# Relative attention on one core: the sums below the diagonal as a 64th bucket, summed by GpSimd and VectorE, and a new order of the steps of a unit

## The chip, the cores and the metric

One core of a Trainium2 chip runs the whole program. The time is the device time in microseconds (us), the median of three runs. TensorE (PE) does matrix products and transposes, ScalarE (ACT) and VectorE (DVE) do elementwise work and reductions, GpSimd (POOL) does elementwise work too, and SyncE (SP) issues the DMAs.

## The reference

Four layers on x of shape (8, 512, 256): relative attention (stage a), a mixture of experts (f), windowed attention (b), and the mixture again (g). The change is in stage a alone. There, with 16 heads of 16 channels:

```python
rp = clip(j - i, -31, 31) + 31                      # bucket of (query i, key j): 63 of them
attn = q @ k.T + (q @ k_table)[i, rp] + (k*scale @ q_table)[j, rp]   # per head
attn = softmax(attn)
out = attn @ v
S = segment_sum(attn over keys, by rp)              # (heads, queries, 63)
out = out + S @ v_table
```

In S the two end buckets collect all keys further than 31 away, below (j < i) and above; the 61 in between hold one key each.

## The kernel before

**Units and tiles.** Stage a walks over 8 batches b and 4 groups g of 4 heads: 32 units. A unit has 4 tiles t of 128 queries. The softmax of a tile takes three engines in a chain: PE `scores` (L2141) into `ps_s`, DVE `maximum` (two halves: add the band of biases `win`, L2543, and take the row maximum, L2544), ACT `exp` (two halves of two heads, L2259) into `prob`. PE's `scores` of the next tile overwrite `ps_s`, so they wait for all four `exp` of this one (`hold(pe, exped, HG * n)`).

**After the softmax.** A tile behind, PE turns `prob` head by head (`probs_T`, 16 a unit, L2108) into one of two banks `ps_p`; ACT (L2232) or DVE (L2524) copies each to `probT`. Two tiles behind, `values` (L2150) multiplies it with v into `ps_o`. The end buckets of `v_table` are folded into v by block of keys: blocks left of the tile's own use v plus the low end, the others v plus the high end. In the tile's own block the keys below the diagonal get the wrong end, which `lower` mends: GpSimd's `mask` (L2324) multiplies the block of `probT` with a triangle `upper`, and PE multiplies the result `below` with `v_step`, the difference of the two ends (L2157), into `ps_o`. The near buckets go through HBM: SP writes a skewable band of `prob` out (`prob_home`) and reads it back skewed as `bins` (`bins_home`), 64 columns a head of which column 0 has weight zero; PE turns them (`bins_T`, 2 a unit) and multiplies them with `bins_w` (`bins`, L2094), and DVE adds the result to `oT` (L2513).

**The other steps.** `q`, `k` and `v` are the projections of units to come, `g_pos`, `g_low`, `g_up`, `s_pos`, `s_neg` and `band` (L2065, L2115) build their bias band, `x_T`, `o_T`, `y`, `y_T` and `logits` belong to a batch's start and end and fall in one unit of four. All steps but the turned ones share one PSUM bank `ps_w`: each fill waits until the one before it is emptied.

**Order.** Three hand-written lists, `RELATIVE_ORDER` (PE), `RELATIVE_SCALAR_ORDER` (ACT) and `RELATIVE_VECTOR_ORDER` (DVE), fix the order of the steps of a unit on each engine. ("probs_T", 4 to 7) are the heads of this unit's tile 0, ("probs_T", 0 to 3) those of the last tile of the unit before. I call the stretch of PE's list from `scores` t to the next one section t.

Of the kernel before, what the change touches and what calls it, by code (L numbers as in the profile page):

```python
# [17 lines left out]
ALU = mybir.AluOpType  # L18
# [3 lines left out]
P = 128  # L22
# [7 lines left out]
HG = 4  # L30
# [942 lines left out]
def window_stage(nc, tag, const, x_d, wqT_d, wkT_d, wvT_d, woT_d, gamma_d, bias_d, y_d, post):  # L973
# [597 lines left out]
    ("scores", 0), ("o_T", 0), ("probs_T", 0), ("probs_T", 1), ("o_T", 1), ("y", 0), ("y_T", 0), ("values", 0), ("probs_T", 2), ("s_pos", 0), ("lower", 0), ("probs_T", 3), ("s_neg", 0),  # L1571
    ("scores", 1), ("band", 0), ("band", 1), ("probs_T", 4), ("probs_T", 5), ("g_pos", 0), ("values", 1), ("probs_T", 6), ("lower", 1), ("probs_T", 7), ("x_T", 0), ("y", 1), ("y_T", 1),
    ("bins_T", 0), ("bins_T", 1), ("v", 0), ("x_T", 1),
    ("scores", 2), ("probs_T", 8), ("probs_T", 9), ("values", 2), ("probs_T", 10), ("bins", 0), ("lower", 2), ("probs_T", 11), ("q", 0), ("out", 0), ("logits", 0),
    ("scores", 3), ("probs_T", 12), ("probs_T", 13), ("g_low", 0), ("values", 3), ("probs_T", 14), ("g_up", 0), ("lower", 3), ("probs_T", 15), ("k", 0),
]
RELATIVE_SCALAR_ORDER = [
    ("o_T", 0), ("probs_T", 0), ("probs_T", 1), ("o_T", 1), ("y_T", 0), ("exp", 0), ("exp", 1), ("probs_T", 2),
    ("band", 0), ("band", 1), ("probs_T", 4), ("probs_T", 5), ("g_pos", 0), ("exp", 2), ("exp", 3), ("x_T", 0), ("y_T", 1), ("bins_T", 0), ("bins_T", 1), ("x_T", 1), ("x", 0),
    ("probs_T", 8), ("probs_T", 9), ("exp", 4), ("exp", 5), ("probs_T", 10),  # L1580
    ("q", 0), ("probs_T", 12), ("probs_T", 13), ("g_low", 0), ("exp", 6), ("exp", 7), ("gate_exp", 0), ("probs_T", 14), ("k", 0),
]
# [26 lines left out]
def has_step(b, g, kind, k):  # L1609

    if kind == "v" and g % 2 or g != ROUND_AT.get(kind, g):
        return False
    if not isinstance(b, int):
        return True
    u = NG * b + g
    if kind in OF_NEXT:
        return b + 1 < B
    if kind in OF_LAST:
        return b >= 1
    if kind in LEAD:  # L1620
        return 0 <= u + LEAD[kind] < NG * B
    lag = {"probs_T": 1, "mask": 1, "values": 2, "lower": 2, "home": 1}.get(kind)
# [10 lines left out]
PAST_STEPS = [("probs_T", h) for h in range(HG)] + [("values", 0), ("lower", 0), ("values", 1), ("lower", 1), ("bins_T", 0), ("bins_T", 1), ("bins", 0), ("out", 0),  # L1633
# [38 lines left out]
def relative_stage(nc, tag, const, x_d, wT_d, rows_d, table_d, base_d, bins_d, bins_base_d, vbase_d, scratch, proj_d, bias_d, gate_d, x1_d, xn_d, xnT_d, gates):  # L1672
# [21 lines left out]
    with ExitStack() as ctx:  # L1694
        s = Store(nc, ctx, tag)
        ident = s.sb("ident", [P, P])
        upper = s.sb("upper", [P, P])
# [6 lines left out]
        v_step = s.sb("v_step", [P, NG, HG, 32])  # L1704
# [106 lines left out]
        lowered = s.sem("lowered")  # L1811
# [4 lines left out]
        small_loads = ((upper, const["upper"]), (iota, const["iota"]), (number, const["token"]), (scale, const["row_scale"]),  # L1816
# [52 lines left out]
        def _(sp):  # L1869
# [85 lines left out]
            def bins_home(b, g, t):  # L1955
# [3 lines left out]
                skewed = bass.AP(src.tensor, src.offset, [[W4 + 1, P], [WIN, HG], [1, XB]])  # L1959
                sp.dma_start(bins[:, g % 2, t, :, :], skewed).then_inc(bins_in[t % 2], 16)  # L1960
# [67 lines left out]
        def _(pe):  # L2028
# [68 lines left out]
            def turn(kind, k, b, g):  # L2097
# [11 lines left out]
                elif kind == "band":  # L2109
                    pe.wait_ge(emptied, section(b, g, "s_neg") + 1)  # L2110
# [33 lines left out]
            def values(b, g, t):  # L2144
# [3 lines left out]
                for c in range(NT):  # L2148
                    for h in range(HG):
                        last = nc.tensor.matmul(ps_o[32 * h:32 * h + 32, t * P:(t + 1) * P], v[:, g, 0 if c < t else 1, c, h, :],  # L2150
                                                probT[:, t % 2, h, c * P:(c + 1) * P], start=(c == 0), stop=False, skip_group_check=True)
                last.then_inc(valued, 1)

            def lower(b, g, t):
                pe.wait_ge(masked, tile_number(b, g, t) + 1)
                for h in range(HG):
                    last = nc.tensor.matmul(ps_o[32 * h:32 * h + 32, t * P:(t + 1) * P], v_step[:, g, h, :], below[:, t % 2, h, :],  # L2157
                                            start=False, stop=True, skip_group_check=True)
                last.then_inc(lowered, 1)

            def unit(b, g):
                for kind, k in relative_steps(b, g, RELATIVE_ORDER):
# [4 lines left out]
                    elif kind == "lower":  # L2167
                        lower(*tile_before(b, g, k, 2))
# [30 lines left out]
        def _(act):  # L2199
# [23 lines left out]
            def turned(kind, k, b, g):  # L2223
# [60 lines left out]
            split_x(0)  # L2284
# [10 lines left out]
            for h in range(HG - 1):  # L2295
                turned("probs_T", HG * (NT - 1) + h, B - 1, NG - 1)
# [8 lines left out]
        def _(pool):  # L2305
# [13 lines left out]
            def mask(b, g, t):  # L2319
                n = tile_number(b, g, t)  # L2320
                wait_copied(pool, b, g, "probs_T", range(HG * t, HG * t + HG))
                if not (isinstance(n, int) and n < 2):
                    pool.wait_ge(lowered, n - 1)
                nc.gpsimd.tensor_tensor(below[:, t % 2, :, :], probT[:, t % 2, :, t * P:(t + 1) * P],  # L2324
                                        upper[:, :].unsqueeze(1).to_broadcast([P, HG, P]), ALU.mult).then_inc(masked, 1)

            def unit(b, g):
                for t in range(NT):
                    if t == 1 and has_step(b, g, "band", 0):
                        b1, g1 = unit_after(b, g, 1)  # L2330
# [35 lines left out]
        def _(dve):  # L2366
            ch = Chain(dve, chain)

            def split_x(b):
                for c in range(KC):  # L2370
                    dve.wait_ge(x_high, KC * b + c + 1)
                    rest_of(nc, xs[1][:, c, :], xT[:, c, :], xs[0][:, c, :]).then_inc(x_split, 1)
# [43 lines left out]
            nc.vector.memset(v_step[:, :, :, :], 0.0)  # L2416
# [17 lines left out]
            for h in range(HG):  # L2434
                ch.mark(nc.vector.tensor_tensor(v_step[:, :, h, 0:AD], vbase[:, 0, :].rearrange("p (g h d) -> p g h d", g=NG, h=HG)[:, :, h, :],
# [313 lines left out]
```

## Time and profile before

| | |
|---|---|
| time, median of 3 runs | 3787.42 us (3783.01 to 3792.72) |
| span of the profiled execution | 3794.8 us |
| stage a in full swing, 32 units | 95 to 1205 us: 1110 us, 34.7 us a unit |
| PE busy in it | 1059.4 us |
| VectorE busy in it | 750.4 us |
| ScalarE busy in it | 686.0 us |
| GpSimd busy in it | 276.9 us |
| granted TensorE clock in it | 0.98 |

The profile gives no time of its own for the profiled execution beside its span of 3794.8 us, which runs from the first to the last instruction; it is 7.4 us above the median of the runs. The trace names, for each instruction, how long its engine sat idle before it and which instruction ended that. An engine's idle time is of interest only where PE waits for it.

### The profile page before, as it was taken

The numbers are of one execution on the slowest core, as the hardware profiler recorded it, in microseconds if no ns is written. First come the engines' busy times: TensorE is split into PE (matmuls) and PEld (weight loads), VectorE is DVE, ScalarE is ACT, GpSimd is POOL, SyncE is SP. The second block draws the span as 40 slices with busy tenths as digits, with TensorE's granted clock in tenths as the row PEclk, the third lists the DMA queues.
The fourth block names the chain that finished last, engine by engine and source line by source line (L and its number), as shares of the span: only waits on it lengthen the run. The fifth ranks groups of instructions, "written<-read, shape, count | busy, mean of one in ns | idle before, by whom it ended". The sixth has DMA issues, their size and how long they took to land. (4 is left out here: it accounts for less than half of the span.)

```text
span 3794.8 us, 92024 instructions
## 1 busy us (share of the span) xinstructions
PE 3512.8 (93%) x32996; PEld 2689.0 (71%) x32996; DVE 2414.5 (64%) x5317; ACT 1809.0 (48%) x3730; POOL 1208.3 (32%) x1135
## 2 busy tenths in 40 slices
PE   6999999999998889999995999999999798999998
PEld 3666666666665678888884777667767687888887
DVE  3676766766665666676653666666666576666664
ACT  1665665666664334444442555545545333444443
POOL 0222222222222262332421433333334344233332
PEclk9999999999999899999997999999999899999999
DMA  4565565565563324443422000000000213343441
GB/s 156 162 174 162 163 179 161 159 182 159 162 174 116 131 73 137 120 117 104 125 63 80 17 21 20 20 18 18 21 18 19 95 67 112 111 122 105 116 120 30
DMA packets 348611, 389.79 MB, mean 103 GB/s; under 512 B 155313, under 2 KB 292145, under 8 KB 334769
## 3 DMA queue, kind: packets, MB, share of 16 engines
q1 hardware_dynamic: 323634, 350.92, 30.0%
q0 software_dynamic: 24576, 33.57, 5.1%
q8 instruction: 246, 4.03, 0.5%
q14 instruction: 155, 1.27, 0.1%
HBM read 246.70 MB, written 137.69 MB: 101 GB/s over the span
## 5 line engine op out<-in xcount | busy, mean ns | idle before, releaser
L2324 POOL TENSOR_TENSOR a_below<-a_probT,a_upper 128x512 f32<-128x512 f32 x128 | 164.2, 1283 | 741.1 <-DVE a_probT L2524 549.8
L1420 POOL TENSOR_TENSOR b_prob<-b_prob,b_rinv 128x512 f32<-128x512 f32 (+1 forms) x256 | 237.8, 933 | 379.4 <-DVE b_rinv L1481 379.3
L2259 ACT ACTIVATE a_prob<-a_ps_s,a_low 128x512 f32<-128x512 f32 x512 | 318.3, 691 | 55.1 <-DVE a_low L2544 53.9
L2108 PE MATMUL a_ps_p<-a_ident,a_prob 128*128 128x128 f32 x2048 | 314.9, 287 | 13.2 <-ACT a_band L2236 9.0
L2544 DVE TENSOR_REDUCE a_low<-a_ps_s 128x2 f32<-128x1024 f32 x256 | 313.5, 1225 | 8.8
L1358 ACT ACTIVATE b_prob<-b_score,b_low 128x256 f32<-128x256 f32 (+1 forms) x512 | 241.6, 474 | 123.5 <-DVE b_low L1476 121.6
L2108 PEld LDWEIGHTS a_ps_p<-a_ident,a_prob 128*128 128x128 f32 x2048 | 221.7, 143 | 101.6 <-issue 75.3
L197 ACT ACTIVATE g_gelu<-g_ps_g 128x512 f32<-128x512 f32 x160 | 95.7, 598 | 380.9 <-PE g_ps_u L171 380.9
L197 ACT ACTIVATE f_gelu<-f_ps_g 128x512 f32<-128x512 f32 x160 | 95.7, 598 | 379.5 <-PE f_ps_u L171 379.5
L2232 ACT COPY a_probT<-a_ps_p 128x512 f32<-128x512 f32 x352 | 195.0, 590 | 170.6 <-PE a_ps_p L2108 170.0
L213 DVE TENSOR_TENSOR g_raw<-g_gelu,g_ps_u 128x512 f32<-128x512 f32 x160 | 110.0, 688 | 203.8 <-ACT g_gelu L197 191.5
L213 DVE TENSOR_TENSOR f_raw<-f_gelu,f_ps_u 128x512 f32<-128x512 f32 x160 | 110.0, 688 | 201.5 <-ACT f_gelu L197 189.9
L824 POOL DMA_INDIRECT x<-f_eo,f_index_scatter x64 | 120.6, 1885 | 367.4 <-DVE f_eo L905 352.8
L824 POOL DMA_INDIRECT out<-g_eo,g_index_scatter x64 | 119.7, 1870 | 368.5 <-DVE g_eo L905 353.9
L1476 DVE CUSTOM_DVE_ANT_0 b_score<-b_ps_s,b_bias 128x256 f32<-128x256 f32 (+1 forms) x512 | 178.2, 386 | 73.8 <-PE b_ps_s L1299 71.5
L2543 DVE TENSOR_TENSOR a_ps_s<-a_ps_s,a_win 128x320 f32<-128x320 f32 (+1 forms) x256 | 135.0, 527 | 135.3 <-PE a_ps_s L2141 130.2
L1485 DVE COPY b_probT<-b_ps_p 128x512 f32<-128x512 f32 (+1 forms) x256 | 155.5, 617 | 61.5 <-PE b_ps_p L1307 59.8
L186 PE MATMUL g_ps_d<-g_d_rest,g_h_high 128*128 128x256 f32 x640 | 182.0, 284 | 10.1 <-DVE g_eo L905 6.9
L186 PE MATMUL f_ps_d<-f_d_rest,f_h_high 128*128 128x256 f32 x640 | 181.9, 284 | 10.1 <-DVE f_eo L905 6.9
L186 PE MATMUL f_ps_d<-f_d_high,f_h_high 128*128 128x256 f32 x640 | 178.8, 279 | 0.0
L186 PE MATMUL g_ps_d<-g_d_high,g_h_high 128*128 128x256 f32 x640 | 178.8, 279 | 0.0
L186 PE MATMUL f_ps_d<-f_d_high,f_h_rest 128*128 128x256 f32 x640 | 178.7, 279 | 0.0
(409 smaller groups left out, 10237.9 us busy)
## 6 DMA issues: line engine op xcount, KB each, us to landing
a_win<-band SPq DMA_DIRECT2D x128, 384.0 KB, 5.1
prob<-a_prob SPq DMA_DIRECT2D x128, 384.0 KB, 3.9
shift<-a_gbias SPq DMA_DIRECT2D x64, 256.0 KB, 2.1
a_shifted<-shift SPq DMA_DIRECT2D x256, 64.0 KB, 2.1
a_bins<-prob SPq DMA_DIRECT2D x128, 128.0 KB, 3.7
f_gT<-in_WgT SPq DMA_DIRECT2D x16, 1024.0 KB
f_uT<-in_WuT SPq DMA_DIRECT2D x16, 1024.0 KB
f_dT<-in_WdT SPq DMA_DIRECT2D x16, 1024.0 KB, 4.8
```

The lines of the kernel that those rows point to most:

```text
L186: last = nc.tensor.matmul(ps_d[t // 2][:, t % 2, :], h[b][:, slot, t * P:(t + 1) * P], d[a][:, j, :], start=(j == 0 and t % 2 == 0 and (a, ...
L197: nc.scalar.activation(gelu[:, slot % 2, :], ps_g[slot % 2][:, :], ACT.Gelu).then_inc(gelu_ready, 1)
L213: nc.vector.tensor_tensor(raw[:, slot % 2, :], gelu[:, slot % 2, :], ps_u[slot % 2][:, :], ALU.mult).then_inc(h_ready, 1)
L824: nc.gpsimd.indirect_dma_start(rows_y, bass.IndirectOffsetOnAxis(mix.index[1][:, q, t:t + 1], 0), eo[:, q, t, :], None, bounds_check=B * T ...
L1358: nc.scalar.activation(prob[:, h % 8, lo * P:], score[:, h % 8, lo * P:], ACT.Exp, bias=low[:, h % 8:h % 8 + 1], scale=-1.0, accum_out=rsu ...
L1420: nc.gpsimd.tensor_tensor(part, part, by_row, ALU.mult).then_inc(divided, 1)
L1476: nc.vector.tensor_tensor_reduce(out=score[:, h % 8, lo * P:], in0=ps_s[k // 2 % 2][r][:, k % 2, lo * P:], in1=bias[:, h, lo * P:], scale= ...
L2108: last = nc.tensor.transpose(bank[:, c * P:(c + 1) * P], prob[:, t % 2, h, 32 + c * P:32 + (c + 1) * P], ident[:, :])
L2232: last = nc.scalar.copy(probT[:, t % 2, h, :], ps_p[i][:, :])
L2259: nc.scalar.activation(prob[:, t % 2, h, 32:32 + T], ps_s[pair][:, r, :], ACT.Exp, bias=low[:, h:h + 1]).then_inc(exped, 1)
L2324: nc.gpsimd.tensor_tensor(below[:, t % 2, :, :], probT[:, t % 2, :, t * P:(t + 1) * P], upper[:, :].unsqueeze(1).to_broadcast([P, HG, P]), ...
L2544: nc.vector.reduce_max(low[:, 2 * pair:2 * pair + 2], both[:, :, :], AX.X, negate=True).then_inc(maxed, 1)
```

## The change

The triangle moves to the other side of the transpose. GpSimd's `mask` now reads `prob` (as soon as the four `exp` of a tile are done) and multiplies it with `under`; DVE's new `under_sum` (step "below") adds the 128 columns of each head up into column 0 of `bins`, whose weights in `bins_w` are no longer set to zero. So `bins_T` and `bins` carry the correction, and the four matmuls of `lower` are gone. `bins_home` reads back 63 columns a head in place of 64. New waits: `exp` waits until the mask of two tiles before is done (it overwrites `prob`), `mask` until `under_sum` of two tiles before is done, `bins_T` for the sums of its two tiles. What waited for `lowered` now waits for `valued`. `split_x` (step "x") is done in two halves. The three lists are new.

```diff
 RELATIVE_ORDER = [
-    ("scores", 0), ("o_T", 0), ("probs_T", 0), ("probs_T", 1), ("o_T", 1), ("y", 0), ("y_T", 0), ("values", 0), ("probs_T", 2), ("s_pos", 0), ("lower", 0), ("probs_T", 3), ("s_neg", 0),
...
+    ("scores", 0), ("probs_T", 0), ("probs_T", 1), ("s_pos", 0), ("probs_T", 2), ("values", 0), ("y_T", 0), ("o_T", 0), ("y", 0), ("probs_T", 3),
+    ("probs_T", 4), ("s_neg", 0), ("bins_T", 0),
+    ("scores", 1), ("o_T", 1), ("band", 0), ("band", 1), ("g_pos", 0), ("probs_T", 5), ("values", 1), ("probs_T", 6), ("y_T", 1), ("v", 0),
+    ("bins_T", 1), ("x_T", 0), ("probs_T", 7),
...
-                skewed = bass.AP(src.tensor, src.offset, [[W4 + 1, P], [WIN, HG], [1, XB]])
-                sp.dma_start(bins[:, g % 2, t, :, :], skewed).then_inc(bins_in[t % 2], 16)
+                skewed = bass.AP(src.tensor, src.offset + 1, [[W4 + 1, P], [WIN, HG], [1, XB - 1]])
+                sp.dma_start(bins[:, g % 2, t, :, 1:XB], skewed).then_inc(bins_in[t % 2], 16)
...
                 elif kind == "band":
-                    pe.wait_ge(emptied, section(b, g, "s_neg") + 1)
+                    for kind_of in ("s_pos", "s_neg"):
+                        pe.wait_ge(emptied, section(b, g, kind_of) + 1)
...
                 elif kind == "bins_T":
                     for t in range(2):
                         pe.wait_ge(bins_in[t], 16 * (2 * u + k + 1))
+                    pe.wait_ge(belowed, NT * u + 2 * k + 2)
...
-            def lower(b, g, t):
-                pe.wait_ge(masked, tile_number(b, g, t) + 1)
-                for h in range(HG):
-                    last = nc.tensor.matmul(ps_o[32 * h:32 * h + 32, t * P:(t + 1) * P], v_step[:, g, h, :], below[:, t % 2, h, :],
-                                            start=False, stop=True, skip_group_check=True)
-                last.then_inc(lowered, 1)
...
                     act.wait_ge(prob_out[t % 2], 16 * (2 * (NG * b + g) + t // 2))
+                    act.wait_ge(masked, n - 1)
...
             def mask(b, g, t):
                 n = tile_number(b, g, t)
-                wait_copied(pool, b, g, "probs_T", range(HG * t, HG * t + HG))
+                hold(pool, exped, HG * n + HG, held)
                 if not (isinstance(n, int) and n < 2):
-                    pool.wait_ge(lowered, n - 1)
-                nc.gpsimd.tensor_tensor(below[:, t % 2, :, :], probT[:, t % 2, :, t * P:(t + 1) * P],
-                                        upper[:, :].unsqueeze(1).to_broadcast([P, HG, P]), ALU.mult).then_inc(masked, 1)
+                    pool.wait_ge(belowed, n - 1)
+                nc.gpsimd.tensor_tensor(below[:, t % 2, :, :], prob[:, t % 2, :, 32 + t * P:32 + (t + 1) * P],
+                                        under[:, :].unsqueeze(1).to_broadcast([P, HG, P]), ALU.mult).then_inc(masked, 1)
...
+            def under_sum(b, g, t):
+                dve.wait_ge(masked, tile_number(b, g, t) + 1)
+                nc.vector.reduce_sum(bins[:, g % 2, t, :, 0:1], below[:, t % 2, :, :], AX.X).then_inc(belowed, 1)
```

In the setup the building of `v_step` and the zeroing of two rows of `bins_w` are gone.

**PE, end of section 2** of a unit with none of the steps of a batch's end (L2150 is `values`, L2094 `bins`, L2157 `lower`, L2056 `q`, L2125 the turn of `oT` called `out`, L2108 `probs_T`, L2141 `scores`). Before:

```order
L2108 MATMUL a_ps_p<-a_ident,a_prob 128x128 x8
L2150 MATMUL a_ps_o<-a_probT,a_v 32x128 x16
L2108 MATMUL a_ps_p<-a_ident,a_prob 128x128 x4
L2094 MATMUL a_ps_w<-a_binsT,a_bins_w 64x512 x2
L2157 MATMUL a_ps_o<-a_below,a_v_step 32x128 x4
L2108 MATMUL a_ps_p<-a_ident,a_prob 128x128 x4
L2056 MATMUL a_ps_w<-a_x_high,a_w_rest 128x512
```

Now, the same section up to `scores` of tile 3 (L2097 is `bins`, L2155 `values`, L2130 `out`, L2068 `g_low`, L2146 `scores`):

```order
L2111 MATMUL a_ps_p<-a_ident,a_prob 128x128 x8
L2097 MATMUL a_ps_w<-a_binsT,a_bins_w 64x512 x2
L2155 MATMUL a_ps_o<-a_probT,a_v 32x128 x16
L2111 MATMUL a_ps_p<-a_ident,a_prob 128x128 x12
L2130 MATMUL a_ps_p<-a_ident,a_oT 128x128 x4
L2068 MATMUL a_ps_w<-a_k_low,a_tables 128x512
L2146 MATMUL a_ps_s<-a_k_low,a_q 32x384 x4
```

`bins` stands before `values`, and `q` (L2059 now) has gone to section 3, so that `values`, three `probs_T`, `out`, `g_low` and the scores lie between `bins` and the next steps that need `oT` or its bank.

**PE, the start of section 1**, behind the scores of tile 1 (L2115 is the two `band` turns). Before:

```order
L2141 MATMUL a_ps_s<-a_k_up,a_q 32x288 x4
L2115 MATMUL a_ps_p<-a_ident,a_summed 128x4x32 x8
L2108 MATMUL a_ps_p<-a_ident,a_prob 128x128 x8
L2065 MATMUL a_ps_w<-a_k_low,a_tables 128x512
L2150 MATMUL a_ps_o<-a_probT,a_v 32x128 x16
```

Now:

```order
L2146 MATMUL a_ps_s<-a_k_up,a_q 32x288 x4
L2119 MATMUL a_ps_p<-a_ident,a_summed 128x4x32 x8
L2068 MATMUL a_ps_w<-a_k_low,a_tables 128x512
L2111 MATMUL a_ps_p<-a_ident,a_prob 128x128 x4
L2155 MATMUL a_ps_o<-a_probT,a_v 32x128 x16
```

`g_pos` (L2065, L2068 now) has come between the `band` turns, which fill both banks `ps_p`, and the next turn into such a bank.

**VectorE, section 0 of a unit.** Before, behind both halves of the maximum of tile 0, up to the first half of tile 1 (L2543 and L2544 are `maximum`, L2509 `s_pos` and `s_neg`, L2524 a copy to `probT`):

```order
L2509 TENSOR_TENSOR a_summed<-a_ps_w,a_shifted 128x512
L2524 COPY a_probT<-a_ps_p 128x512
L2509 TENSOR_TENSOR a_summed<-a_ps_w,a_shifted 128x512
L2543 TENSOR_TENSOR a_ps_s<-a_ps_s,a_win 128x2x192
L2544 TENSOR_REDUCE a_low<-a_ps_s 128x2
```

Now, from the first half's maximum of tile 0 (L2539 is `under_sum`, L2515 the copy to `probT`):

```order
L2500 TENSOR_TENSOR a_summed<-a_ps_w,a_shifted 128x512
L2534 TENSOR_TENSOR a_ps_s1<-a_ps_s1,a_win 128x2x160
L2535 TENSOR_REDUCE a_low<-a_ps_s1 128x2
L2515 COPY a_probT<-a_ps_p1 128x512
L2515 COPY a_probT<-a_ps_p0 128x512
L2539 TENSOR_REDUCE a_bins<-a_below 128x4
L2500 TENSOR_TENSOR a_summed<-a_ps_w,a_shifted 128x512
L2534 TENSOR_TENSOR a_ps_s0<-a_ps_s0,a_win 128x2x192
```

`s_pos` now stands between the two halves of the maximum; one more copy and the new sum stand ahead of `s_neg`.

## Rows read from the trace of the kernel before

**Rows 1.** The page: busy time of each engine, and slices of the span.
```profile
PE 3512.8 (93%) x32996; PEld 2689.0 (71%) x32996; DVE 2414.5 (64%) x5317; ACT 1809.0 (48%) x3730; POOL 1208.3 (32%) x1135
...
PE   6999999999998889999995999999999798999998
```

**Rows 2.** Busy time by stretch of time; the last row is stage a.
```profile
core 0: us, PE busy (x) PEld busy (x) DVE busy (x) ACT busy (x) POOL busy (x), PEclk, DMA share, GB/s
...
95.00:1205.00 1110.00, 1059.38 (x16908) 699.13 (x16906) 750.35 (x1182) 685.99 (x1191) 276.88 (x278) 0.98 0.59 165
```

**Rows 3.** What PE's matmuls waited for, 95 to 1205 us: total, times, longest.
```profile
PE a_ps_w L2056 <- DVE a_oT L2513: 18.7, 14, 1.9
PE a_ps_p L2108 <- ACT a_band L2236: 9.0, 30, 0.3
PE a_ps_p L2125 <- ACT a_probT L2232: 3.8, 3, 1.7
PE a_ps_s L2141 <- ACT a_prob L2259: 3.7, 4, 1.9
...
PE a_ps_p L2121 <- DVE a_probT L2524: 2.8, 11, 0.4
```

**Rows 4.** PE in order of time, section 0: start us, us, what.
```profile
614.05 1.08 PE L2150 MATMUL a_ps_o<-a_probT,a_v 128*32 128x128 f32 x32
615.06 0.66 PE L2108 MATMUL a_ps_p<-a_ident,a_prob 128*128 128x128 f32 x4
615.56 1.02 PE L2065 MATMUL a_ps_w<-a_q,a_tables 128*128 128x512 f32 x2
616.51 0.43 PE L2157 MATMUL a_ps_o<-a_below,a_v_step 128*32 128x128 f32 x8
616.87 0.66 PE L2108 MATMUL a_ps_p<-a_ident,a_prob 128*128 128x128 f32 x4
617.36 1.12 PE L2065 MATMUL a_ps_w<-a_q,a_tables 128*128 128x512 f32 x2
```

**Rows 5.** PE in order of time, the `band` turns and the next.
```profile
657.24 1.15 PE L2108 MATMUL a_ps_p<-a_ident,a_prob 128*128 128x128 f32 x8 [0.32 <-ACT a_band L2236]
```

**Rows 6.** All engines in order of time, `q` behind `bins`.
```profile
742.58 1.23 DVE L2544 TENSOR_REDUCE a_low<-a_ps_s 128x2 f32<-128x1024 f32 x1
743.72 0.68 DVE L2513 TENSOR_TENSOR a_oT<-a_oT,a_ps_w 128x512 f32<-128x512 f32 x1
...
744.45 0.50 PE L2056 MATMUL a_ps_w<-a_x_high,a_w_rest 128*128 128x512 f32 x1 [1.89 <-DVE a_oT L2513]
```

**Rows 7.** Groups by line: count, busy us, mean ns, idle before.
```profile
L2324 POOL TENSOR_TENSOR a_below<-a_probT,a_upper 128x512 f32<-128x512 f32 x128 | 164.2, 1283 | 741.1 <-DVE a_probT L2524 549.8 <-ACT a_probT L2232 191.2
L2524 DVE COPY a_probT<-a_ps_p 128x512 f32<-128x512 f32 x160 | 110.3, 691 | 63.2 <-PE a_ps_p L2108 61.5
L2259 ACT ACTIVATE a_prob<-a_ps_s,a_low 128x512 f32<-128x512 f32 x512 | 318.3, 691 | 55.1 <-DVE a_low L2544 53.9 <-PE a_ps_p L2108 0.9
L2544 DVE TENSOR_REDUCE a_low<-a_ps_s 128x2 f32<-128x1024 f32 x256 | 313.5, 1225 | 8.8
L2232 ACT COPY a_probT<-a_ps_p 128x512 f32<-128x512 f32 x352 | 195.0, 590 | 170.6 <-PE a_ps_p L2108 170.0
L2157 PE MATMUL a_ps_o<-a_below,a_v_step 128*32 128x128 f32 x1024 | 54.5, 285 | 0.0
L2543 DVE TENSOR_TENSOR a_ps_s<-a_ps_s,a_win 128x384 f32<-128x384 f32 x128 | 71.8, 561 | 50.4 <-PE a_ps_s L2141 50.1
```

**Rows 8.** What VectorE waited for, 95 to 1205 us.
```profile
DVE a_ps_s L2543 <- PE a_ps_s L2141: 124.5, 92, 2.5
```

**Rows 9.** The masks: duration ns min/median/max.
```profile
L2324 POOL TENSOR_TENSOR a_below<-a_probT,a_upper x128: 1267/1282/1303, 100.8 to 1209.1; 128x512 f32<-128x512 f32 x128
```

**Rows 10.** The read back of `bins`, from issue to landing.
```profile
a_bins<-prob SPq DMA_DIRECT2D x128, 128.0 KB, 3.7
```

More of the change, by code:

```diff
@@ L1576 @@
+    ("scores", 2), ("x_T", 1), ("probs_T", 8), ("probs_T", 9), ("bins", 0), ("values", 2), ("probs_T", 10), ("probs_T", 11), ("logits", 0), ("y", 1),
+    ("probs_T", 12), ("out", 0), ("g_low", 0),
+    ("scores", 3), ("probs_T", 13), ("q", 0), ("values", 3), ("g_up", 0), ("probs_T", 14), ("probs_T", 15), ("k", 0),
 ]
 RELATIVE_SCALAR_ORDER = [
-    ("o_T", 0), ("probs_T", 0), ("probs_T", 1), ("o_T", 1), ("y_T", 0), ("exp", 0), ("exp", 1), ("probs_T", 2),
-    ("band", 0), ("band", 1), ("probs_T", 4), ("probs_T", 5), ("g_pos", 0), ("exp", 2), ("exp", 3), ("x_T", 0), ("y_T", 1), ("bins_T", 0), ("bins_T", 1), ("x_T", 1), ("x", 0),
@@ L1580 @@
-    ("probs_T", 8), ("probs_T", 9), ("exp", 4), ("exp", 5), ("probs_T", 10),
-    ("q", 0), ("probs_T", 12), ("probs_T", 13), ("g_low", 0), ("exp", 6), ("exp", 7), ("gate_exp", 0), ("probs_T", 14), ("k", 0),
+    ("probs_T", 0), ("probs_T", 1),
+    ("exp", 0), ("probs_T", 2), ("o_T", 0), ("y_T", 0), ("exp", 1), ("bins_T", 0), ("o_T", 1), ("band", 0), ("band", 1),
+    ("exp", 2), ("g_pos", 0), ("exp", 3), ("y_T", 1), ("x_T", 0), ("x", 0), ("bins_T", 1), ("probs_T", 7), ("x_T", 1), ("probs_T", 8), ("probs_T", 9),
@@ L1582 @@
+    ("exp", 4), ("probs_T", 10), ("probs_T", 11), ("exp", 5), ("x", 1), ("probs_T", 12), ("gate_exp", 0), ("g_low", 0), ("probs_T", 13), ("q", 0),
+    ("exp", 6), ("exp", 7), ("probs_T", 14), ("probs_T", 15), ("k", 0),
 ]
 RELATIVE_VECTOR_ORDER = [
-    ("max", 0), ("max", 1), ("in_norm", 0), ("y", 0), ("s_pos", 0), ("probs_T", 3), ("s_neg", 0),
-    ("max", 2), ("max", 3), ("probs_T", 6), ("probs_T", 7), ("o", 0), ("y", 1), ("v", 0), ("y_stats", 0),
-    ("max", 4), ("max", 5), ("x", 0), ("bins", 0), ("probs_T", 11), ("out", 0), ("y_norm", 0), ("logits", 0),
@@ L1587 @@
-    ("max", 6), ("max", 7), ("g_up", 0), ("in_stats", 0), ("gate_end", 0), ("probs_T", 15),
+    ("in_norm", 0),
+    ("max", 0), ("s_pos", 0), ("max", 1), ("y", 0), ("probs_T", 3), ("probs_T", 4), ("below", 0), ("s_neg", 0),
+    ("max", 2), ("max", 3), ("probs_T", 5), ("probs_T", 6), ("o", 0), ("v", 0), ("x", 0),
+    ("max", 4), ("bins", 0), ("max", 5), ("below", 1), ("in_stats", 0), ("y", 1), ("x", 1), ("logits", 0), ("y_stats", 0),
+    ("max", 6), ("out", 0), ("max", 7), ("g_up", 0), ("y_norm", 0), ("below", 2), ("below", 3), ("gate_end", 0),
@@ L1621, in has_step @@
         return 0 <= u + LEAD[kind] < NG * B
-    lag = {"probs_T": 1, "mask": 1, "values": 2, "lower": 2, "home": 1}.get(kind)
+    lag = {"probs_T": 1, "mask": 1, "below": 1, "values": 2, "home": 1}.get(kind)
     tile = {"probs_T": k // HG}.get(kind, k)
@@ L1630, in relative_steps @@
     return [step for step in order if has_step(b, g, *step)]
-PAST_STEPS = [("probs_T", h) for h in range(HG)] + [("values", 0), ("lower", 0), ("values", 1), ("lower", 1), ("bins_T", 0), ("bins_T", 1), ("bins", 0), ("out", 0),
+PAST_STEPS = [("probs_T", h) for h in range(HG)] + [("values", 0), ("values", 1), ("bins_T", 0), ("bins_T", 1), ("bins", 0), ("out", 0),
               ("o_T", 0), ("o_T", 1), ("y", 0), ("y", 1), ("y_T", 0), ("y_T", 1), ("logits", 0)]
@@ L1696, in relative_stage @@
         ident = s.sb("ident", [P, P])
-        upper = s.sb("upper", [P, P])
+        under = s.sb("under", [P, P])
         iota = s.sb("iota", [P, P])
@@ L2472, in _ @@
             dve.sem_inc(masks_set, 1)
-            split_x(0)
+            for c in range(KC):
+                split_x(0, c)
             for d in range(2):
```

69 lines of the change are left out of this document (30 added, 39 removed).

## The prediction

> **What bounds the kernel now.** I read the page first: PE is busy 93% of the span and no other engine above 64% [rows 1]. Then the stretch of stage a, the only one the change touches: in 1110 us PE is busy 1059.4, at a granted clock of 0.98, VectorE 750, ScalarE 686, GpSimd 277 [rows 2]. So the stage is PE's work plus the 1110 - 1059.4 = 50.6 us in which PE stands still, and the reader should look for two things only: PE work that goes, and PE stalls that go or come. The list of PE's waits names most of the 50.6 us [rows 3]: 18.7 us in which `q` waits for VectorE to empty `bins`, 9.0 us behind the copies of `band`, 3.8 us of `out` behind a copy to `probT`, 3.7 us of `scores` behind `exp`, 2.8 us of `bins_T` behind a copy. GpSimd stood idle for 741 us ahead of its masks [rows 7], so its own speed bounds nothing today.
>
> **Term 1, `lower` goes.** 128 tiles had one each. Its four matmuls (eight passes) are shown busy for 0.43 us, but they overlap their neighbours, so the price is the distance to the next start: `lower` starts at 616.51 and the next turn at 616.87, 0.36 us [rows 4]. Without it that turn would start where `lower` did. 128 x 0.355 = 45 us. Lower bound: the rate of `values` without any wait, 32 passes from 614.05 to 615.06, so eight passes 0.25 us and 128 of them 32 us [rows 4]. Upper bound: the whole busy time, 54.5 us [rows 7]. I take 45, since the distance between two starts is what PE pays.
>
> **Term 2, the stalls that the new order takes away.** `q` stalls because `bins` is emptied by VectorE behind both halves of the maximum (742.58 + 1.23 before the 0.68 us of L2513), while PE reaches `q` 1.89 us earlier [rows 6]. Now VectorE empties `bins` between the halves, and PE comes back to that bank only for `g_low`, behind `values`, three turns and `out`, about 3.6 us of work (1.0 + 3 x 0.5 + 0.5 from the distances in [rows 4], plus waits): the 18.7 us go. The turn behind `band` waits 0.32 us, 30 times [rows 3, 5]; now `g_pos`, 0.95 us between starts [rows 4], lies between, and ScalarE's copy is done meanwhile: 9.0 us go. `out` now comes a turn later, and the two `bins_T` are apart from each other, each behind copies that had a step more of time: 3.8 + 2.8 us go. Sum 34.3 us. The rest, 16 us of short waits in many places, I leave as it is.
>
> **Term 3, new stalls.** I laid the new lists side by side with the durations of [rows 7] (a maximum half 0.56 + 1.23, an `exp` half 2 x 0.62, a copy 0.59 on ScalarE and 0.69 on VectorE). The chain scores, first half, second half, `exp` must fit beside PE's work in every section. Section 0: VectorE starts when the scores end (0.0), maximum to 1.8, `s_pos` (filled by 2.0) to 2.8, second half to 4.6, second `exp` to 5.9; PE has two turns, `s_pos`, a turn, `values`, two turns, `s_neg`, `bins_T`, 0.5 x 6 + 1.0 x 3 = 6.0 us, and wants the next scores then. That is tight but fits. Section 2: first half to 1.8, `bins` to 2.5, second half to 4.3; ScalarE does `exp`, two copies, and the second `exp` to 6.0; PE's work is `bins`, `values`, five turns, `out`, `g_low`, 3 x 1.0 + 6 x 0.5 = 6.0 us. Tight again, and the third turn needs the bank of the first of the two copies, which stands behind the first `exp`: about 0.2 us. In section 3 `k` comes when VectorE has just emptied `g_up` behind the second half: 0 to 0.1 us. I put 0.25 us a unit, 8 us in all; the bounds are 0 and, if each section misses by 0.4 us, 128 x 0.4 = 51 us.
>
> **What costs nothing, and its cover.** The sum on VectorE: the trace has no such reduce of 512 elements from SBUF. Half of the reduce of 1024, 1225 ns, is 0.61 us, a copy of 512 is 0.69 us [rows 7]; the dearest case is the whole 1.225 us. I take 0.65: 128 x 0.65 = 83 us more, and 32 copies of 0.69, 22 us, go to ScalarE: 0.48 us more a tile. The cover is VectorE's own waiting for scores, 124.5 us in 92 of some 128 tiles [rows 8], 0.97 us a tile; VectorE comes to (750 + 61) / (1110 - 71) = 78% busy. ScalarE gets 32 x 0.59 = 19 us, 68% busy. The mask is the same instruction on the same shape, 1.28 us [rows 9]; it now runs straight behind the `exp`, four heads ahead of the copies it waited for. What queues behind it on GpSimd is the sums of the band and the powers, and what waits for it is the `exp` two tiles later, some 16 us on; the mask itself waits for the sum of two tiles before, which VectorE does at the latest behind the last maximum of the unit. `bins_T` 0 moves a section up, before the scores of tile 1. Its data are the tiles 0 and 1 of the unit before, read back in 3.7 us from issue [rows 10], issued in section 3 of that unit, two sections ahead; even twice 3.7 us is covered. 252 bytes a row in place of 256 change nothing for the same reason. The setup loses a few VectorE instructions that lie beside PE's folding matmuls: 0.
>
> **Sum.** 45 + 34 - 8 = 71 us less: the profiled 3794.8 becomes 3724. The runs' median lies 7.4 us below the span, and from 3787.4 the forecast is 3716 us, -1.9%. The likeliest case's own range: 32 + 34 - 25 = 41 us less to 54.5 + 50.6 = 105 us less, 3682 to 3746.
>
> **Rivals.** A. *Only `lower` pays* (chance 0.18): the order removes 34 us of stalls and makes as many, in the tight sections 0 and 2 where scores wait for `exp`. For it: today that wait is 3.7 us with longer sections [rows 3], and VectorE has more to do in each. Against: the account above has PE at or behind the chain everywhere. Time: 3787 - 45 = 3742, down to gains of 20 us, 3767. B. *The gain is lost in new waits* (0.06): sections 0 and 2 miss by 1.1 us each, 64 x 1.1 = 70 us, and it ends within 0.3% (11 us, about what this kernel's runs can tell from no change): 3787. It would need VectorE's step ahead of the second half (`s_pos`, `bins`) to come late from PE in every unit. C. *VectorE is held up by the masks* (0.07). The masks now fall where VectorE computes the maxima. If every mask held a VectorE instruction up for its whole 1.28 us [rows 9], then with the 0.48 us of the new sum a tile is 1.76 us later, 0.97 of which is covered [rows 8]: 0.79 x 128 = 101 us against the gain of 71, 3817 us, slower. It decides at 71 / 128 = 0.55 us beyond the cover, 1.5 us a tile later than today. Against it: the masks' own durations spread by 36 ns only over 128 of them [rows 9], so GpSimd shows no hold today. The Trainium skill, "SBUF — State Buffer", section "Who interferes with whom", says that a VectorE instruction with two inputs in SBUF, or a copy or `tensor_scalar` in a two-port mode, and a GpSimd instruction that reads SBUF exclude each other for a whole instruction, while reductions do not; by that rule only the split of x and the normalisations could be held, not the maxima, which read PSUM. That holds the chance of C low.
>
> **Chances.** Forecast 0.69, A 0.18, B 0.06, C 0.07. Faster by over 0.3%: the forecast and A, 0.87; within: 0.05 from B; slower: C and the worse end of B, 0.08. Range: the forecast's low end moved in to 3685 (both upper bounds together are unlikely) and its high end moved out into A, to 3755: 3685 to 3755 leaves out B, C and A's weaker end.
>
> **What would show it.** Right, step by step: 1024 PE instructions fewer; PE's waits for `oT` and `band` gone from the list; PE idle in the stage about 25 us in place of 50.6; the stage about 1040 us long; the new reduce near 0.65 us; masks still at 1.28 us, and VectorE's wait for scores down from 124 us to some 60. Wrong: `scores` waiting for `exp` for tens of us, turns waiting for copies on ScalarE (third turn of section 2), `exp` waiting for a mask, or masks and VectorE instructions longer than now.

## The result

The changed kernel takes 3766.2 us (median of 4, 3756.3 to 3768.0) against 3789.6 for the kernel before beside it: ratio 0.9939, 95% interval 0.992 to 0.9957. Measured once more (below, e10) it gave 0.9912, 0.9895 to 0.9928. So it is faster, by some 23 us where 71 were forecast, and at 3766 it lies outside the range of 3685 to 3755.

In the profiled runs the span went from 3794.8 to 3764.3 us. The first matmul of stage f, which marks the end of stage a, shows where; first the kernel before, then the changed one (start us, us, what):

```profile
1246.66 1.11 PE L517 MATMUL f_ps_x<-f_ident,scores 128*128 128x128 f32 x4 [5.67 <-DMA fs_bits<-in_bits]
```

```profile
1209.99 1.12 PE L517 MATMUL f_ps_x<-f_ident,scores 128*128 128x128 f32 x4 [5.26 <-DMA fs_bits<-in_bits]
```

Stage a is 36.7 us shorter; some 6 us of that are lost again over the rest of the program, in which nothing was changed, and I leave them aside. The two spans differ by 30.5 us and the medians by 23, as the profiled execution of the kernel before was one of its longer ones.

**The profile after.** The page answers to [rows 1]: the 1024 instructions of `lower` are gone from PE.

```profile
PE 3448.0 (92%) x31972; PEld 2682.6 (71%) x31972; DVE 2469.2 (66%) x5406; ACT 1828.8 (49%) x3762; POOL 1207.1 (32%) x1135
```

The stage, here from 95 us to shortly before its last turns, answers to [rows 2]:

```profile
95.00:1172.00 1077.00, 989.49 (x15888) 687.78 (x15886) 805.95 (x1275) 702.67 (x1219) 274.96 (x275) 0.97 0.60 170
```

PE stands still for 1077 - 989.5 = 87.5 us, where it was 50.6 of 1110 before. The list of PE's waits (95 to 1190 us: total, times, longest) says behind whom, and answers to [rows 3]:

```profile
PE a_ps_p L2111 <- DVE a_o L2523: 40.2, 8, 7.5
PE a_ps_p L2111 <- ACT a_probT L2227: 12.0, 24, 2.3
PE a_ps_w L2059 <- DVE a_gbias L2495: 10.6, 7, 7.8
...
PE a_ps_s L2146 <- ACT a_prob L2254: 4.2, 3, 2.0
```

The waits for `oT` (18.7 us) and `band` (9.0) are gone or all but gone, as forecast. In their place are two that come 7 or 8 times and last up to 7.8 us: a turn behind VectorE's `o` (the emptying of `out`), and `k` behind `g_up`. Seven is the number of batches that have a next one. VectorE's own waits name the cause in their second row. The first row answers to [rows 8]: VectorE's wait for scores is 126.6 us where some 60 were forecast.

```profile
DVE a_ps_s L2534 <- PE a_ps_s L2146: 126.6, 100, 4.9
DVE a_in_stats L2372 <- DMA a_xi<-in_x: 58.1, 7, 9.5
```

VectorE stands 58.1 us in 7 waits for the load of the next batch's rows. The shortest of them in order of time:

```profile
652.36 0.39 SPq L1889 DMA_DIRECT2D a_xi<-in_x  x1
...
654.51 0.68 DVE L2539 TENSOR_REDUCE a_bins<-a_below 128x4 f32<-128x512 f32 x1
...
659.43 1.41 DVE L2372 BATCH_NORM_STATS2 a_in_stats<-a_xi 128x6 f32<-128x256 f32 x4 [4.24 <-DMA a_xi<-in_x]
...
661.64 0.50 DVE L2534 TENSOR_TENSOR a_ps_s<-a_ps_s,a_win 128x320 f32<-128x320 f32 x1
...
664.08 1.09 PE L2111 MATMUL a_ps_p<-a_ident,a_prob 128*128 128x128 f32 x8 [2.31 <-DVE a_o L2523]
```

SyncE issues the load at 652.36, behind the DMAs of bands and windows; it lands 7 us later. VectorE's new list has `in_stats` in section 2, ahead of the maxima of tile 3, so VectorE is there at 655.2 and waits; the maximum of tile 3, whose scores were done before 657.7, starts at 661.64, and everything that queues behind it is late: `out`'s copy, `exp`, `g_up`, `k`. The kernel before issued the load at the same point, but its VectorE came to `in_stats` only behind `g_up`:

```profile
670.12 0.39 SPq L1886 DMA_DIRECT2D a_xi<-in_x  x1
```

```profile
680.31 1.38 DVE L2376 BATCH_NORM_STATS2 a_in_stats<-a_xi 128x6 f32<-128x256 f32 x4
```

10.2 us after the issue there, 2.8 us (655.2 - 652.4) here. In the other six batches the changed kernel's VectorE is at `in_stats` even before the load is issued, as here, where it is free from 375.3 and the issue comes at 377.17:

```profile
374.62 0.68 DVE L2539 TENSOR_REDUCE a_bins<-a_below 128x4 f32<-128x512 f32 x1
```

```profile
377.17 0.39 SPq L1889 DMA_DIRECT2D a_xi<-in_x  x1
```

```profile
383.78 0.43 DVE L2372 BATCH_NORM_STATS2 a_in_stats<-a_xi 128x6 f32<-128x256 f32 x1 [8.49 <-DMA a_xi<-in_x]
```

From issue to landing the load takes 6.6 to 8.3 us (median 7.8) in these seven batches.

### The profile page after: what moved, and what is told of

It reads as the page before. It is cut to its first block and busy times, and to the rows that moved or that the text cites. A ratio compares the mean times of both kernels' runs of the same rounds, so it can differ in the third digit from the quotient of the medians.

```text
span 3764.3 us, 90205 instructions
## 1 busy us (share of the span) xinstructions
PE 3448.0 (92%) x31972; PEld 2682.6 (71%) x31972; DVE 2469.2 (66%) x5406; ACT 1828.8 (49%) x3762; POOL 1207.1 (32%) x1135
## 5 line engine op out<-in xcount | busy, mean ns | idle before, releaser
L2321 POOL TENSOR_TENSOR a_below<-a_prob,a_under 128x512 f32<-128x512 f32 x128 | 163.7, 1279 | 672.3 <-ACT a_prob L2254 565.4
L2111 PE MATMUL a_ps_p<-a_ident,a_prob 128*128 128x128 f32 x2048 | 301.4, 284 | 54.5 <-DVE a_o L2523 40.2
L2111 PEld LDWEIGHTS a_ps_p<-a_ident,a_prob 128*128 128x128 f32 x2048 | 234.3, 144 | 160.5 <-issue 73.4
L2227 ACT COPY a_probT<-a_ps_p 128x512 f32<-128x512 f32 x384 | 213.7, 592 | 115.6 <-PE a_ps_p L2111 109.0
L186 PE MATMUL g_ps_d<-g_d_high,g_h_rest 128*128 128x256 f32 x640 | 178.3, 279 | 0.0
```

The costliest lines, as they stand in the source:

```text
L186: last = nc.tensor.matmul(ps_d[t // 2][:, t % 2, :], h[b][:, slot, t * P:(t + 1) * P], d[a][:, j, :], start=(j == 0 and t % 2 == 0 and (a, ...
L2111: last = nc.tensor.transpose(bank[:, c * P:(c + 1) * P], prob[:, t % 2, h, 32 + c * P:32 + (c + 1) * P], ident[:, :])
L2227: last = nc.scalar.copy(probT[:, t % 2, h, :], ps_p[i][:, :])
```

## The experiments

Theory L: the load's lateness took the gain. Rival S: the new sums on VectorE and the tight sections took it. Three of the kernels leave something out and give wrong values, and serve to price it: e4 leaves `lower` out, e8 and e9 sum only 8 of the 128 columns of a head.

| kernel | us, median of 4 (e4 5, e9 10) | ratio to before beside it (95%) |
|---|---|---|
| changed | 3766.2 | 0.9939 (0.992 to 0.9957) |
| e1: `in_stats` at the unit's end again | 3728.6 | 0.983 (0.9814 to 0.9847) |
| e2: load issued earlier | 3696.3 | 0.9753 (0.9724 to 0.9783) |
| e3: new computation, old order | 3815.1 | 1.0064 (1.0047 to 1.0081) |
| e4: before, without `lower` | 3780.1 | 0.9964 (0.995 to 0.9978) |
| e5: before, `in_stats` early | 3870.1 | 1.0193 (1.0162 to 1.0225) |
| e6: old computation, new order, early load | 3747.3 | 0.9882 (0.9854 to 0.991) |
| e7: e1 and e2 together | 3713.8 | 0.9786 (0.976 to 0.9813) |
| e8: e2 with a short sum | 3696.3 | 0.9745 (0.9719 to 0.9771) |
| e9: e3 with a short sum | 3787.9 | 0.9989 (0.9974 to 1.0005) |
| e10: changed, again | 3766.0 | 0.9912 (0.9895 to 0.9928) |

**e1, the statistics back.**

```diff
-    ("max", 4), ("bins", 0), ("max", 5), ("below", 1), ("in_stats", 0), ("y", 1), ("x", 1), ("logits", 0), ("y_stats", 0),
-    ("max", 6), ("out", 0), ("max", 7), ("g_up", 0), ("y_norm", 0), ("below", 2), ("below", 3), ("gate_end", 0),
+    ("max", 4), ("bins", 0), ("max", 5), ("below", 1), ("y", 1), ("x", 1), ("logits", 0), ("y_stats", 0),
+    ("max", 6), ("out", 0), ("max", 7), ("g_up", 0), ("in_stats", 0), ("y_norm", 0), ("below", 2), ("below", 3), ("gate_end", 0),
```

> The changed kernel with one step of VectorE moved: the statistics of the next batch's rows (`in_stats`) go back from section 2, ahead of the maxima of tile 3, to the end of the unit, behind `g_up`, where they stood before. Theory L (the load): the gain I forecast is there and is eaten by VectorE standing 58.1 us in 7 waits for the load of `xi`, of which PE waits 40.2 us behind `out` and some 10 us behind `g_up`; then this kernel takes about 3766 - 50 = 3716 us (3706 to 3728) and the wait for the load is under 10 us. Rival S (the new sum on VectorE and the tight sections take the gain): the load's wait is only where VectorE spends slack that it had; then this kernel stays within 15 us of the changed one, 3751 to 3766 us, and PE waits for copies and scores in its place.

Measured: 3728.6 us, 37.6 us under the changed kernel, at the edge of theory L's 3706 to 3728. Rival S's "within 15 us" falls; but it is 13 us short of the 50. The load's wait is down to 6.1 us in 5 waits, not gone. And PE now waits 14.5 us in 6 waits for the summed biases, a stall that neither kernel had: the statistics stand ahead of the maxima of the next unit's first tile.

```profile
DVE a_in_stats L2372 <- DMA a_xi<-in_x: 6.1, 5, 1.6
```

```profile
PE a_ps_w L2076 <- DVE a_summed L2500: 14.5, 6, 3.3
```

**e2, the early load.** SyncE's list alone:

```diff
                 home(b, g, 1)
+                if has_step(b, g, "in_stats", 0):
+                    load_x(b + 1)
                 if has_step(b, g, "band", 0):
                     band_rows(*unit_after(b, g, 1))
...
-                if has_step(b, g, "in_stats", 0):
-                    load_x(b + 1)
```

> The changed kernel with the order of VectorE as it is, and SyncE's issue of the load of `xi` moved ahead of the band's and windows' DMAs of the unit, to behind the home trips of tile 0 (some 8 us earlier). If it is the lateness of the load and not the place of the statistics as such that costs (theory L), this gives most of the same 50 us: 3712 to 3735 us, with the wait for the load under 15 us. If the statistics cost by standing ahead of the maxima of tile 3 (2.2 us of work, 7 times, 15 us), 3730 us or a little more. Rival S: within 15 us of the changed kernel.

Measured: 3696.3 us, 70 us under the changed kernel and 2.5% under before: better than theory L said (3712 to 3735). In its trace VectorE has no wait for this load left after the first batch's, and stage f starts at 1141.19 us where it started at 1209.99. The place of `in_stats` was right; it wanted its data. The load, issued earlier, also takes less time to land: 4.3 to 5.6 us in place of 6.6 to 8.3. Its stage, and what PE still waits for (95 to 1103 us and 95 to 1090 us):

```profile
95.00:1103.00 1008.00, 971.88 (x15874) 676.45 (x15873) 805.04 (x1274) 698.90 (x1217) 273.96 (x275) 0.99 0.63 181
```

```profile
PE a_ps_p L2111 <- ACT a_probT L2227: 8.0, 23, 1.1
PE a_ps_p L2119 <- DVE a_summed L2500: 5.3, 5, 1.4
PE a_ps_p L2126 <- DMA a_bins<-prob: 4.5, 4, 1.7
PE a_ps_s L2146 <- ACT a_prob L2254: 4.2, 3, 2.0
```

PE stands 36 us. That is 51 us less than in the changed kernel, while the time fell by 70. The count of PE instructions in the stage is nearly the same in both, 15888 and 15874, but their busy time is 17.6 us less, and the granted clock 0.99 in place of 0.97. So the rest of the 70 us is in matmuls that take less time. In the 16 us around the first wait shown above the changed kernel's clock was 0.89; behind PE's waits it was 0.50 for a while, which is the lower of its two levels, 1.2 GHz. The second row is the stretch before the fall, in which PE was busy for 1.26 of 4.7 us, the third the matmuls of `k` behind it:

```profile
654.50:670.70 16.20, 12.69 (x189) 7.87 (x189) 10.43 (x24) 8.81 (x15) 3.58 (x3) 0.89 0.38 122
...
661.60:666.30 4.70, 1.26 (x9) 0.86 (x8) 4.60 (x9) 1.84 (x3) 1.01 (x1) 1.00 0.00 0
...
666.50:669.00 2.50, 2.50 (x6) 1.64 (x6) 2.50 (x5) 1.45 (x3) 1.28 (x1) 0.50 0.29 111
```

The matmuls of `k` start 0.43 us apart there; those of `q`, of the same shape, start 0.23 to 0.24 us apart in the same trace at 658.4 to 659.3, at a clock of 1.00.

**e5, the same fault put into the kernel before.**

```diff
-    ("max", 4), ("max", 5), ("x", 0), ("bins", 0), ("probs_T", 11), ("out", 0), ("y_norm", 0), ("logits", 0),
-    ("max", 6), ("max", 7), ("g_up", 0), ("in_stats", 0), ("gate_end", 0), ("probs_T", 15),
+    ("max", 4), ("max", 5), ("in_stats", 0), ("x", 0), ("bins", 0), ("probs_T", 11), ("out", 0), ("y_norm", 0), ("logits", 0),
+    ("max", 6), ("max", 7), ("g_up", 0), ("gate_end", 0), ("probs_T", 15),
```

> The kernel before with one step moved: `in_stats` on VectorE goes ahead to section 2, behind the maxima of tile 2, as the change has it; nothing else. Theory L: the load is issued as before, so VectorE waits for it 7 times for 5 to 9 us, and PE behind it: 30 to 55 us slower than before, 3822 to 3848 us. Rival S: the place of this step is not what costs: within 12 us of before, 3781 to 3805 us.

Measured: 3870.1 us, 79 us slower than before, more than the 30 to 55 expected. VectorE's wait is what theory L says; PE's wait behind `bins` has grown from 18.7 us to 74.0, since in the old list `bins` too queues behind `in_stats`. That is 55 of the 79 us; the stage's granted clock is also lower, 0.96 against 0.98:

```profile
DVE a_in_stats L2376 <- DMA a_xi<-in_x: 50.9, 7, 8.3
```

```profile
PE a_ps_w L2056 <- DVE a_oT L2513: 74.0, 19, 9.8
```

**e7, both mends.** The edits of e1 and e2 in one kernel.

> The changed kernel with both mends: the early load, and the statistics back at the unit's end. The mend of the load alone took 70 us off, that of the place alone 38 us. If the place at the end costs by itself (2.2 us of VectorE ahead of the maxima of tile 0, where PE waited 14.5 us for the summed biases), this is slower than the early load alone by 10 to 35 us: 3706 to 3731 us. If the early load also does something else good, such as freeing SyncE's queue, it is at or under 3700 us.

Measured: 3713.8 us, 15 us faster than e1 and 17 us slower than e2. The 95% intervals of e7 (0.976 to 0.9813) and e2 (0.9724 to 0.9783) overlap a little, but in the traces too stage f starts later, at 1163.29 us against 1141.19. So the end of the unit is the worse place for `in_stats` even when its data are there: PE still waits 9.5 us for the summed biases.

```profile
PE a_ps_w L2076 <- DVE a_summed L2500: 9.5, 6, 1.6
```

So the 13 us that e1 lacked of theory L's 50 are not the price of the place: with the same place and the load in time the kernel reaches theory L's 3716. They go with e1's load, which was still late. Its waits are 6.1 us and its stage has a granted clock of 0.98 against e7's 0.99; how the rest of the 15 us adds up is not shown.

**e4, the price of `lower` alone.**

```diff
                                                 probT[:, t % 2, h, c * P:(c + 1) * P], start=(c == 0), stop=(c == NT - 1), skip_group_check=True)
-                last.then_inc(valued, 1)
+                last.then_inc(lowered, 1)

             def lower(b, g, t):
-                pe.wait_ge(masked, tile_number(b, g, t) + 1)
-                for h in range(HG):
-                    last = nc.tensor.matmul(ps_o[32 * h:32 * h + 32, t * P:(t + 1) * P], v_step[:, g, h, :], below[:, t % 2, h, :],
-                                            start=False, stop=True, skip_group_check=True)
-                last.then_inc(lowered, 1)
+                pass
```

(The copies to `probT` wait for `masked` as well as for `lowered`.)

> The kernel before with the four matmuls of `lower` left out (the end buckets of keys in the tile's own block below the diagonal are then wrong; masks, waits and orders are as before). It prices term 1 with no work put in its place: by distance between starts 45 us, 3744 us (bounds 32 to 54.5 us: 3735 to 3757). The difference to the kernel with the new computation in the old order is the price of the sums, the copies and the new waits: 0 by the forecast, 20 us or more by rival S.

Measured: 3780.1 us, 12.6 us less, which is less than even the lower bound of 32 that I had set for the term. PE's waits, 95 to 1205 us, show where the other 32 us went:

```profile
PE a_ps_w L2056 <- DVE a_oT L2510: 25.1, 28, 2.3
PE a_ps_w L2056 <- DVE a_gbias L2501: 14.3, 29, 0.5
PE a_ps_w L2065 <- DVE a_summed L2506: 12.1, 30, 1.7
```

The wait for `oT` comes 28 times in place of 14 and is 6 us longer, and the waits for `g_up` (none before) and for the summed biases at this line (1.2 us, once) come in nearly every unit: together some 32 us more. In the old order VectorE's list ended those stretches; what PE saved it waited.

**e3, the new computation in the old order.** The lists of before without `lower`, with `("below", 0)` ahead of `s_neg`, `("below", 1)` behind the maxima of tile 2, `("below", 2), ("below", 3)` behind `g_up`, and `("x", 1)` beside `("x", 0)`.

> The new computation in the old order: the changed kernel with the three lists of before, `lower` taken out of PE's, the sums (`below`) put into VectorE's where the new list has them, the two halves of `x` side by side, and the square root of the batch's end at its old place on GpSimd. The forecast's term 1 alone: 45 us less than before if VectorE's new sums are hidden (3742 us; 3735 to 3757). If the sums on VectorE cost what they take beyond its slack, 3760 to 3790 us. Theory L has no waits for the load here.

Measured: 3815.1 us: slower than before by 22 us and than e4 by 35. PE waits 42.0 us for `oT`:

```profile
PE a_ps_w L2055 <- DVE a_oT L2500: 42.0, 28, 2.9
```

**e9 and e8, the short sum, in the old and in the new order.** Both:

```diff
-                nc.vector.reduce_sum(bins[:, g % 2, t, :, 0:1], below[:, t % 2, :, :], AX.X).then_inc(belowed, 1)
+                nc.vector.reduce_sum(bins[:, g % 2, t, :, 0:1], below[:, t % 2, :, 0:8], AX.X).then_inc(belowed, 1)
```

> The new computation in the old order, with the sum over only 8 of the 128 columns a head (the 64th bucket is wrong), 64 us of VectorE less than with the whole sum. The old order with the new computation took 3815 us, the kernel before without `lower` 3780. If the sums on VectorE are what costs those 35 us, because VectorE's chain and not PE ends each tile in the old order, this is near the latter: 3775 to 3795 us. If the 35 us come from the new waits of `exp`, `mask` and `bins_T`, it stays at 3805 to 3815 us.

> The changed kernel with the early load, and the sum over only 8 of the 128 columns a head (so the 64th bucket is wrong): VectorE has some 0.57 us less a tile, 73 us in all, and all waits stay. It asks what bounds the stage now. If PE: at most 8 us less, 3688 to 3700 us. If VectorE's chain: 25 to 70 us less, 3626 to 3671 us.

The sum's instruction falls from 676 to 177 ns, 64 us in all:

```profile
L2539 DVE TENSOR_REDUCE a_bins<-a_below x128: 666/676/684, 102.1 to 1174.6; 128x4 f32<-128x512 f32 x128
```

```profile
L2539 DVE TENSOR_REDUCE a_bins<-a_below x128: 168/177/184, 101.1 to 1109.5; 128x4 f32<-128x32 f32 x128
```

In the old order that gives 27 us (3815.1 to 3787.9), in the new order nothing (3696.3 and 3696.3). So the 0.5 us of each sum that was left out is on the path in the old order and off it in the new. PE's waits in e9 are those of e4 again (28.4 us for `oT` in 28 waits; e4 25.1); the 8 us that e9 lies over e4 have no cause shown.

**e6, the order alone.** The kernel before with the changed kernel's three lists, `lower` behind the turn that follows `values`, the split of x in halves, and the early load.

> The computation of before (masks of `probT`, `lower` on PE, no sums on VectorE) in the new order, with `lower` behind the turn that follows `values`, the power for the batch's end one step earlier on GpSimd, and the early load. Against the changed kernel with the early load (3696 us) it tells what the new computation is worth in the new order. If there PE is the bound, `lower` costs its 45 us: 3735 to 3750 us. If VectorE's chain is the bound as it proved to be in the old order (where leaving `lower` out gave 12.6 us), the 83 us of sums and the 45 us of `lower` cancel or worse: 3680 to 3710 us.

Measured: 3747.3 us, at the upper edge of what PE as the bound gives (3735 to 3750). The order with its data in time is worth 44 us with the old computation, and the new computation some 50 more in that order (51 by the medians, 49 by the two ratios). One stall of e6 is neither the price of `lower` nor of the order alone: at the start of seven batches' first units VectorE waits for GpSimd's power before the normalisation, which in e2 it does not, and PE's longest waits for copies fall in the same stretches. So 44 is probably too low for the order and 50 too high for the computation.

```profile
DVE a_xi L2391 <- POOL a_in_rstd L2349: 28.8, 7, 4.4
```

```profile
PE a_ps_p L2112 <- ACT a_probT L2237: 17.2, 12, 3.6
```

**e10, the changed kernel again.**

> The changed kernel as it is, once more, beside runs of before of the same chip and time: 0.992 to 0.996 of before, as first measured. If it falls below 0.985, the comparison of the mended kernels with it is not to be trusted across runs.

Measured: 0.9912 (0.9895 to 0.9928), just below the 0.992 to 0.996 expected and a little lower than the first time (0.992 to 0.9957), the intervals just overlapping; nowhere near the 0.9753 of e2. The medians are the same, 3766. By the ratios the early load is worth 60 to 70 us.

## Why the prediction was wrong, step by step

- **The step that failed is "term 3, new stalls".** I laid the lists side by side for a unit with none of the steps of a batch's start and end, and put 8 us. The changed list had moved a step that waits for a DMA, `in_stats`, from behind the unit's last maxima to ahead of them, and I never asked when its load is issued. That is one step in one unit of four, and it cost 70 us (e2 against changed), more than the 51 us that I had as the term's upper bound. Without it PE still stands 36 us in the stage where 25 were forecast, so the rest of the term was small by some 11 us. Shown both ways: mended by SyncE's list alone, and brought into the kernel before by moving the step alone (79 us, e5).
- **What bounds the kernel.** "PE's work plus 50.6 us of standing still" was right for the new order and wrong for the old. In the old order PE is 95% busy, and yet 45 us of its work were worth 12.6 (e4). A busy share near the top did not mean that PE's work ended each stretch. VectorE's cover was misread too: its wait for scores was to fall from 124.5 us to some 60 and is 126.6 in the changed kernel, so the sums were not paid out of it.
- **Term 1, `lower`, 45 us.** Right where it was to be paid: 3747.3 - 3696.3 = 51 us in the new order, inside the bounds of 32 to 54.5; the new computation's other parts are in that number too, with the sums at 0 (e8), and so is e6's stall behind GpSimd. Of the 47 us by which e6's stage is longer than e2's, 42.5 are busy time of PE (1014.4 against 971.9) and 4.5 are standing (40.6 against 36.1), which is close to the term's 45. By itself in the old order it is 12.6. The new order is the condition of this term, which I had written as a term of its own.
- **Term 2, the stalls taken away, 34 us.** The two large waits went. (The cover of the first, 1.0 + 3 x 0.5 + 0.5, adds up to 3.0 us and not to 3.6; it was enough.) The 2.8 us of `bins_T` did not: in e2 it waits 4.1 us behind a copy and 4.5 us for the read back of `bins`, which the prediction held to be covered. With the terms' net of 34 - 8 = 26 us against 44 measured for the order (e6), it was too small. The trace shows why: e6 has PE standing 40.6 us of 1055 and the kernel before 50.6 of 1110, only 10 us less, but PE's busy time is 45 us less for the same work (1059.4 us for 16908 instructions, 1014.4 for 16876), at a granted clock of 1.00 in place of 0.98 ([rows 2], and e6's row below). The clock has about 15 of the 45 us: the stretches at 0.50 add up to 37.5 us in the stage of the kernel before and to 6.8 in e6, and half of the difference is 15. For the other 30 the trace suggests, and no run shows, waits that fall while the matmuls before them still count as busy. The weight loads have such waits: behind a copy to `probT`, `values` waited 48.0 us in the kernel before and 26.0 in e6.

```profile
95.00:1150.00 1055.00, 1014.44 (x16876) 691.15 (x16875) 720.36 (x1147) 702.46 (x1214) 274.02 (x274) 1.00 0.60 173
```

```profile
PEld a_ps_o L2150 <- ACT a_probT L2232: 48.0, 73, 1.3
```

```profile
PEld a_ps_o L2155 <- ACT a_probT L2237: 26.0, 36, 0.8
```

- **The sum on VectorE.** 0.65 us forecast, 0.676 measured; hidden, as forecast, in the new order (e8). But three quarters of it cost 27 us in the old (e9).
- **The mask on GpSimd.** As forecast, 1.28 us; the new wait of `exp` for it shows in no list. Rival C (masks hold VectorE up so far that the change loses) is refuted: with the load in time the masks run where they ran, and the kernel is at 3696. The hold itself exists, on two instructions a batch and not on every mask (below). **Rival B** gave 3787 from misses in every unit; the loss came in one unit of four, and the kernel is faster by 0.6 to 0.9%.
- **Rival A** gave 3742 to 3767, and 3766 lies in that; its mechanism is not what happened. It had `lower` pay and the order give back what it took; but the order pays 44 us (e6), and the loss is one wait in one unit of four.
- **The sum without the fault.** 3716 forecast, 3696 measured (e2), within the likeliest case's own range of 3682 to 3746. It is 20 us off because both parts were too small: the order gave 18 us more than its terms' net, the new computation some 5 more. The clock's share stood in no term.

## What to carry to other kernels

When a list of steps is laid out anew, go through every step that waits for a DMA, also those that come once in several rounds, and compare the time from the issue to the step's new place with the time to landing; here 2.8 us or less against 6.6 to 8.3. Work taken off a busy engine pays only where that engine ends the stretch: test it by leaving the work out, before anything is put in its place (12.6 us of 45 here). And an order and a computation can each be worth little or less than nothing alone (the new computation +22 us in the old order) and much together: -96 us.

## What the runs showed of the hardware

A VectorE instruction that uses SBUF in one of two ways and starts beside a running GpSimd mask ends only behind the mask. In the changed kernel the four normalisations of a batch's rows (`tensor_scalar`, SBUF to SBUF), which take 0.40 us each and about 1.4 together, took 2.17 where a mask ran:

```profile
667.17 1.28 POOL L2321 TENSOR_TENSOR a_below<-a_prob,a_under 128x512 f32<-128x512 f32 x1 [4.39 <-ACT a_prob L2254]
667.40 2.17 DVE L2382 TENSOR_SCALAR a_xi<-a_xi,a_in_mv,a_in_rstd 128x256 f32<-128x256 f32 x4
...
```

```profile
L2382 DVE TENSOR_SCALAR a_xi<-a_xi,a_in_mv,a_in_rstd x32: 395/402/1210, 8.3 to 948.9; 128x256 f32<-128x256 f32 x32
```

The longest of the 32 is 1210 ns, three times the median, and the first of the four is that long in each of the seven batches. The second half of the split of x, a `tensor_tensor` with both inputs in SBUF, is held in the same way in each of the seven batches, 1470 to 1479 ns in place of 693; in the kernel before, where no mask runs beside it, none is over 693:

```profile
L150 DVE TENSOR_TENSOR a_x_rest<-a_xT,a_x_high x16: 685/693/1479, 28.7 to 972.2; 128x512 fp32r<-128x512 f32 x16
```

```profile
L150 DVE TENSOR_TENSOR a_x_rest<-a_xT,a_x_high x16: 680/684/693, 30.9 to 990.0; 128x512 fp32r<-128x512 f32 x16
```

The masks stay at 1255 to 1299 ns, and the new reduction at 666 to 684 ns, masks beside it or not. The Trainium skill, "SBUF — State Buffer", section "Who interferes with whom", says that GpSimd can hold a `tensor_scalar` in a two-port mode and an instruction with two inputs in SBUF, and that a reduction is never held; by that rule the trace agrees. These are the two steps that the prediction named under rival C. The price on VectorE is 0.8 us for each of the two, some 11 us in seven batches; what of it reaches PE no run shows.
